# Attention low parts: VectorE 448 and GpSimd 320 of 768 columns, GpSimd after VectorE, five full buffers

## What was changed

Of the 768 columns of a step (both halves laid side by side), GpSimd now makes the low part of columns 0 to 319 and VectorE that of columns 320 to 767. GpSimd additionally waits until VectorE has made its share of the same step. `e_full` has five buffers instead of four. The exponential and the copy remain one operation each.

```diff
-    FULLS, SLOTS = 4, 7
+    FULLS, SLOTS = 5, 7
+    CUT = 320
...
+        def side(t, k, columns):
+
+            return t[:, k].rearrange("p x n -> p (x n)")[:, columns]
...
             def lo_of(h, n):                                   # gpsimd
                 pool.wait_ge(e_hi_made, h * STEPS + n + 1)
+                pool.wait_ge(lo_dve, h * STEPS + n + 1)
                 at_least(pool, o_done, h * STEPS + n - SLOTS + 1)
-                e = slot(h, n)
-                pool.tensor_tensor(e_lo[:, e, 0], e_full[:, full(h, n), 0], f32(e_hi[:, e, 0]), ALU.subtract).then_inc(lo_pool, 1)
+                e, mine = slot(h, n), slice(0, CUT)
+                pool.tensor_tensor(side(e_lo, e, mine), side(e_full, full(h, n), mine), f32(side(e_hi, e, mine)), ALU.subtract).then_inc(lo_pool, 1)
...
             def lo_of(h, n):                                   # vector
                 dve.wait_ge(e_hi_made, h * STEPS + n + 1)
                 at_least(dve, o_done, h * STEPS + n - SLOTS + 1)
-                e = slot(h, n)
-                dve.tensor_tensor(e_lo[:, e, 1], e_full[:, full(h, n), 1], f32(e_hi[:, e, 1]), ALU.subtract).then_inc(lo_dve, 1)
+                e, mine = slot(h, n), slice(CUT, 2 * CHUNK)
+                dve.tensor_tensor(side(e_lo, e, mine), side(e_full, full(h, n), mine), f32(side(e_hi, e, mine)), ALU.subtract).then_inc(lo_dve, 1)
```

## The computation

```python
x_norm = _layernorm(x_flat, ln_gamma, ln_beta)
qkv = x_norm @ qkv_w.T + qkv_b              # 8 heads of 48, N = 2304 positions
q, k, v = (qkv[0], qkv[1], qkv[2])
q = q + local_q                             # layer-normed depthwise 7x7 convolution
attn = jax.nn.softmax(jnp.einsum('bhnd,bhmd->bhnm', q, k) * scale, axis=-1)
out = jnp.einsum('bhnm,bhmd->bhnd', attn, v)
out = out.transpose(0, 2, 1, 3).reshape(B, N, C)
out = x_flat + (out @ proj_w.T + proj_b)
# layer 1: depthwise 7x7 convolution, layer norm, 384 -> 1536 -> 384 with gelu and GRN, residual
```

## The kernel as it stood

| | |
|---|---|
| median of 3 runs | 5585.7 us (5578.63 to 5601.11) |
| the profiled execution's own time | 5576.37 us |
| its span in the profile | 5574.6 us |
| PE busy | 4964.8 us (89%) |
| DVE busy | 4376.9 us (79%) |
| ACT busy | 3885.9 us (70%) |
| POOL busy | 2144.6 us (38%) |
| mean granted TensorE clock | 0.973 |
| POOL low part (L835), 128x384 | 1728 times, mean 1115 ns |
| POOL accumulating DMA issue (L840), 1500 to 3500 us | 62 times, 50.2 us in all |

### Its profile

The page is one execution under the profiler, slowest core; times in us unless marked ns, Lnnn a source line. Parts: engine busy times, 40 slices in busy tenths (PEclk is TensorE's granted clock), DMA queues, the critical chain, the costliest instruction groups (busy, mean ns, idle before and its releaser), DMA issues. The chain is left out here.

```text
span 5574.6 us, 110038 instructions
## 1 busy us (share of the span) xinstructions
PE 4964.8 (89%) x40040; PEld 4403.5 (79%) x40040; DVE 4376.9 (79%) x6610; ACT 3885.9 (70%) x5470; POOL 2144.6 (38%) x1995
## 2 busy tenths in 40 slices
PE   7889979888888989989889899989668889999999
PEld 7879967777777777777777777777567878989898
DVE  4456659999999999999999999999444445655655
ACT  6755538888888888888888888888216754434353
POOL 0013326566666666656666566666100000000000
PEclk9999989999999999999999999999889999999999
DMA  4468862232322223232322323230455431111111
GB/s 131 127 184 276 289 192 49 38 63 38 63 38 49 52 38 64 38 63 38 56 45 46 55 38 63 38 64 11 139 186 148 123 71 35 48 35 48 39 39 47
DMA packets 473528, 446.00 MB, mean 80 GB/s; under 512 B 274752, under 2 KB 447296, under 8 KB 466464
## 3 DMA queue, kind: packets, MB, share of 16 engines
q1 hardware_dynamic: 439200, 391.76, 29.5%
q0 software_dynamic: 6144, 14.16, 2.0%
q10 hardware_dynamic: 27648, 33.04, 1.7%
HBM read 258.33 MB, written 180.19 MB: 79 GB/s over the span
## 5 line engine op out<-in xcount | busy, mean ns | idle before, releaser
L835 POOL TENSOR_TENSOR a_e_lo<-a_e_full,a_e_hi 128x384 fp32r<-128x384 f32 x1728 | 1914.7, 1115 | 1105.3 <-ACT a_e_hi L865 1077.4
L859 ACT ACTIVATE a_e_full<-a_ps_s 128x768 f32<-128x768 f32 x1728 | 1403.9, 812 | 443.8 <-PE a_ps_s L967 414.5
L904 DVE TENSOR_REDUCE a_mx_part<-a_ps_m 128x2 f32<-128x768 f32 x1711 | 1623.8, 949 | 47.8 <-PE a_ps_m L950 38.6
L896 DVE TENSOR_TENSOR a_e_lo<-a_e_full,a_e_hi 128x384 fp32r<-128x384 f32 x1728 | 1581.7, 915 | 42.1 <-ACT a_e_hi L865 39.8
L865 ACT ACTIVATE a_e_hi<-a_e_full 128x768 fp32r<-128x768 f32 x1728 | 1449.1, 839 | 0.0
L988 PE MATMUL a_ps_o<-a_e_hi,a_v 64*112 64x384 f32 x6912 | 1200.6, 341 | 26.0 <-POOL a_e_lo L835 15.9
L988 PE MATMUL a_ps_o<-a_e_lo,a_v 64*112 64x384 f32 x6912 | 1182.9, 335 | 0.0
L950 PE MATMUL a_ps_m<-a_k_hi,a_q_hi 48*128 48x384 f32 x3422 | 749.9, 433 | 304.9 <-DVE a_mx_part L904 268.3
L950 PEld LDWEIGHTS a_ps_m<-a_k_hi,a_q_hi 48*128 48x128 f32 x3422 | 326.1, 186 | 717.9 <-DVE a_mx_part L904 674.5
L988 PEld LDWEIGHTS a_ps_o<-a_e_hi,a_v 64*112 64x112 f32 x6912 | 623.1, 174 | 56.5 <-ACT a_e_hi L865 18.7
L988 PEld LDWEIGHTS a_ps_o<-a_e_lo,a_v 64*112 64x112 f32 x6912 | 630.3, 175 | 3.7 <-issue 0.3
(11 more groups left out here) (149 smaller groups left out, 7347.5 us busy)
## 6 DMA issues: line engine op xcount, KB each, us to landing
local<-c_res ACTq DMA_DIRECT2D x192, 168.0 KB, 2.3
v<-n_v SPq DMA_DIRECT2D x24, 1344.0 KB, 7.8
a_v<-v SPq DMA_DIRECT2D x32, 1008.0 KB, 15.4
a_k_hi<-k_hi SPq DMA_DIRECT2D x64, 432.0 KB, 6.8
a_k_lo<-k_lo SPq DMA_DIRECT2D x64, 432.0 KB, 12.7
c_band_raw<-in_taps SPq DMA_DIRECT2D x768, 24.0 KB, 2.0
c_x_raw<-in_x_conv SPq DMA_DIRECT2D x96, 144.0 KB, 2.2
n_xc<-in_x_tok SPq DMA_DIRECT2D x24, 576.0 KB, 6.7
```

The lines of the kernel that those rows point to most:

```text
L835: pool.tensor_tensor(e_lo[:, e, 0], e_full[:, full(h, n), 0], f32(e_hi[:, e, 0]), ALU.subtract).then_inc(lo_pool, 1)
L859: act.activation(e_full[:, full(h, n)], ps_s[:, n % 2, :, 0:CHUNK], ACT.Exp, scale=float(HD) ** -0.5).then_inc(e_made, 1)
L896: dve.tensor_tensor(e_lo[:, e, 1], e_full[:, full(h, n), 1], f32(e_hi[:, e, 1]), ALU.subtract).then_inc(lo_dve, 1)
L904: dve.tensor_reduce(mx_part[:, g % 2, :, i, piece:piece + 1], max_banks(number), AX.X, ALU.max).then_inc(m_free, 1)
```

## Timing with the edit

Run time went down by 4.4%.

| | before | after |
|---|---|---|
| median | 5585.93 us (5578.63 to 5601.11, 4 runs) | 5342.44 us (5339.47 to 5351.59, 4 runs) |
| ratio after / before | | 0.9563, 95% interval 0.954 to 0.9587 |
| span of the profiled execution | 5574.6 us | 5349.8 us |
| steps between 1500 and 3500 us, and one step | 1116, 1.792 us | 1208, 1.656 us |

The account below looks back on a forecast made before the run. VectorE was taken to pace the attention stage; its step would fall from 1.79 to 1.64 us, between 1.57 and 1.70, and 0.15 us times 1728 steps saves 260 us: 5325 us, range 5225 to 5450 us.

Parts of the forecast that it names:

- The main cause: Attention stage: VectorE's and GpSimd's subtractions exclude each other, stretching VectorE's from 0.56 to 1.21 us; ending this gains 260 us.
- The order: Attention stage: GpSimd begins only when VectorE's share is done, running beside the maximum, which shows no such stretching.
- The expectation for the change without its wait: Attention stage: with GpSimd's wait removed, a step of 1.75 to 1.80 us and a kernel of 5480 to 5600 us.
- The 0.07 us for 64 more columns: VectorE's low part: growing from 384 to 448 columns adds about 0.07 us to its 1.50 us step.
- VectorE's 1.57 us: Attention stage: VectorE's step after the change, 1.50 + 0.07 us, the lower end for the step.
- ScalarE's 1.70 us: Attention stage: ScalarE's two records, 1.65 us, or 1.70 with the result taken out every 18th step; an upper bound.
- The way to a slower time: Accumulating stores: 96 held-up GpSimd steps stop TensorE, whose clock drops; 4 us each, 380 us back, 5705 us; slower 0.05.
- GpSimd's time: GpSimd's low part: 320 columns need 0.85 to 0.9 us and end within the maximum of 0.96 us.
- the fifth buffer: Full buffers: a fifth one keeps ScalarE clear of the later low parts; no size given.

## Afterwards

### Why the prediction was right, and where it was not

**The main cause.** VectorE paced the attention stage, and more than half of its low parts (622 of 1116) were held by more than 0.25 us, 616 of them by a GpSimd subtraction that had begun first: all its low parts together took 0.92 us on average, for 0.56 us alone. The change brings such cases down to 29 of 1208, and the step from 1.79 to 1.66 us (the change also lengthens the idle time of VectorE ahead of its operations from 0.03 to 0.11 us a step, one reason why the step gained less than the 0.25 us that the low part's record lost); over 1728 steps that is 235 of the 243 us gained. The prediction named this cause, from a subtraction of 1.21 us beside one of 0.56, and forecast 260 us. Two runs show it, each with one half of the change on the kernel before: GpSimd's wait for VectorE's share added and nothing else gave 5384 us for 5568, ratio 0.9673 (0.965 to 0.9696), with 80 of 1191 low parts held; the shares of 320 and 448 columns and nothing else gave 5378 us for 5564, ratio 0.9673 (0.9645 to 0.97), with 133 of 1186 held.

The Trainium skill, "SBUF — State Buffer", section "Who interferes with whom", states this rule: a VectorE instruction with two SBUF inputs contends with a GpSimd instruction that reads SBUF, the port pair that they share is an exclusive lock, the order of issue decides who blocks, and `tensor_reduce` never contends on trn2. The trace agrees: in all 565 cases between 1500 and 3500 us of the kernel before in which a low part was held by a single GpSimd subtraction that had begun earlier, it ended 0.40 to 0.44 us after GpSimd's, however early it had begun, and every maximum took 0.91 to 0.96 us whether GpSimd worked beside it or not. Alone a low part takes 0.56 us, so about 0.14 us of it can pass beside GpSimd's.

**The order was taken for the whole means; it is one of two.** The prediction put the gain down to GpSimd's wait and saw in the shares only what makes its operation fit. In fact GpSimd at 320 columns and VectorE at 448, without the wait and with four buffers, gave the same ratio as the wait alone: 0.9673 (0.9645 to 0.97). Both together gave 0.9578 (0.956 to 0.9596), so 3.3% and 3.3% make 4.2% and not 6.5%: they remove the same collisions. The expectation for the change without its wait, 5480 to 5600 us, missed for this reason; it took 5403 us. There the timeline shows GpSimd held for 0.44 us in a record of 1.32 us while VectorE does its share, and done 0.13 us before VectorE's next one, so the blocking itself sets a good order: in the kernel with the shares alone GpSimd was held in this way in 644 of 1186 steps, and VectorE was not. In the kernel before, GpSimd's record began inside VectorE's in only 22 of 1116. Why the kernel with 384 columns falls out of that order so much more often was not isolated; that its operation is 0.12 or 0.13 us longer, against 0.13 us to spare, is only an argument.

**The 0.07 us for 64 more columns did not appear in the step.** The prediction set VectorE's step at 1.50 + 0.07 = 1.57 us. The operation itself did grow, from 0.56 to 0.62 us, but undisturbed steps are 1.50 us after as before: 887 of 1208 periods of the maximum lie under 1.56 us, where 417 of 1114 did. The rows of the changed kernel suggest what sets 1.50 us: a maximum must end (2601.02 to 2601.97) before TensorE may fill the pair of banks again (2602.03 to 2602.47), and the next maximum begins at 2602.52, 0.55 us after the last one's end; in that gap the low part of either width nearly fits. No run took this loop apart, so it is a reading of the timeline.

The Trainium skill, "VectorE: DVE Perf Modes", section on the TRN2 errata, gives an fp32 `tensor_tensor` add as (N + 151) / 0.96 ns. An estimate by that page is 557 ns for 384 columns and 624 ns for 448, and the trace agrees with 0.56 and 0.62 us for those that nothing holds.

**The sum was near for partly offsetting reasons.** The prediction placed the step between VectorE's 1.57 us and ScalarE's 1.70 us, at 1.64; it is 1.656 us. But the two operations of ScalarE did not set it: it still stands idle ahead of the exponential for 138 us in 2000, and where one of its records follows right behind another they begin 0.71 and 0.73 us apart, so that their sum of 1.65 us is some 0.2 us above what a step of ScalarE needs. The step is 1.50 us in most cases plus 0.16 us on average, a term that the prediction did not have. The accumulating DMA is nearly half of it: with it left out (v's low part is then missing from the result) the step was 1.585 us and the kernel took 5211 us, against 5564 for the kernel before, and no low part was held any more. Nearly all the rest (102 of 109 us in that run) lies in three steps of each turn of 18: two in which VectorE waits for copies that ScalarE makes late because it takes the result out, and one in which VectorE also folds and transposes the maxima.

**The way to a slower time was real, and priced too high.** The prediction charged 4 us for each of 96 accumulating stores, 380 us. Long stalls come once a head, not three times: between 1500 and 3500 us, 21 periods of the maximum were over 2.7 us and cost 65 us above 1.50 us. And the kernel before had them too, 17 of them for 38 us. The prediction also had TensorE's clock drop; the mean granted clock between 1500 and 3500 us was 0.99 of full speed before and after, and 1.00 with the accumulating DMA left out, so such drops are small here and the change hardly adds to them. All that the accumulating DMA costs after the change is 105 to 123 us.

**GpSimd's time and the fifth buffer.** The prediction gave GpSimd's 320 columns 0.85 to 0.9 us; they take 0.88 us undisturbed. It had them end within the maximum, and that failed: GpSimd begins 0.13 us after VectorE's share has ended, which is 0.21 us into the maximum, and in 1144 of 1160 cases it ended after it, by 0.14 us in the median. This cost nothing, as a low part of VectorE that overlapped it by 0.1 to 0.2 us took 0.63 us on average, as one alone. With 384 columns it ended 0.28 us after the maximum, and low parts overlapped by 0.2 to 0.3 us took 0.66 us for 0.56: this is what the smaller share adds to the order. The prediction said that the fifth buffer keeps ScalarE clear of the later low parts; with four buffers the changed kernel took 5334 us, ratio 0.9578, within the intervals no slower than the change with 0.9563 (0.954 to 0.9587), so nothing had to be kept clear.

### What to carry to other kernels

When one operation shows two durations in the timeline (0.56 and 1.21 us here), look at what the other engine does at its start: the mean of all low parts, 916 ns, hides a collision that an order or a smaller neighbour removes. If two engines must share such work, let the one that paces the stage go first and size the other's share to run beside an operation that it does not disturb, the hand-over counted in: here 0.13 us and then 0.88 us beside a maximum of 0.95, which was 0.14 us too long and still cost nothing, where 1.02 us for 384 columns cost about 1% of the kernel's time. Gains of two remedies for one collision do not add, so measure each alone before both are credited.

### What the runs showed of the hardware

- Blocking can set the order by itself. In the change without its wait, GpSimd's 320-column subtraction, begun 0.04 or 0.05 us after VectorE's, took 1.32 us for 0.88, and VectorE's stayed at 0.63 us; between 1500 and 3500 us it was so in 599 of the 600 steps in which GpSimd's began inside VectorE's.
- The record that begins first is not always the one that goes first. Of the low parts that VectorE began while GpSimd was issuing the accumulating DMA (0.81 us) in the changed kernel, between 1500 and 3500 us, all 12 were held and took 1.79 to 2.88 us, until after GpSimd's next low parts; 8 of them had begun 0.04 to 0.45 us before these. Whether the issue or the low parts behind it held them was not taken apart.
- A hold-up on GpSimd's queue spreads to three engines. After a wait of 2.42 us ahead of one DMA issue, VectorE's subtraction was 2.49 us long, TensorE stood 2.32 us and ScalarE 2.52 us.
- With GpSimd waiting for VectorE's semaphore, its operation begins 0.13 us after the end of VectorE's record, so that this time has to be reckoned into its share too.
